# Where VectorE loads its expert register and waits for table steps in the expert tiles, and where the last rows are normed

**Profiler page.** How to read it: one execution, slowest core, us unless ns; L and a number is a source line. 1 busy time by engine, 2 the same in 40 slices (tenths; PEclk the granted TensorE clock), 3 DMA queues, 4 the chain that set the end, 5 groups by cost and what they waited for, 6 DMA issues and landing times.

```text
span 397.5 us, 12415 instructions
## 1 busy us (share of the span) xinstructions
PE 324.4 (82%) x3727; PEld 259.0 (65%) x3727; DVE 269.0 (68%) x834; ACT 225.7 (57%) x550; POOL 234.8 (59%) x354
## 2 busy tenths in 40 slices
PE   7454979898979889797874399999999999999850
PEld 2121556576657556575653299898878999999750
DVE  7454888999999999897547246555565445445842
ACT  2230477798968879585761265555435666665430
POOL 7769150425476867555476246888886555655550
PEclk9755588999989999898885599999999999999995
DMA  5678351665463735120111466767666677768934
GB/s 146 140 208 266 110 161 58 191 116 180 154 184 90 200 112 154 60 62 30 32 36 47 133 192 198 215 184 212 176 184 185 195 210 210 202 203 258 376 111 158
DMA packets 57119, 63.00 MB, mean 158 GB/s; under 512 B 14109, under 2 KB 40116, under 8 KB 56896
## 3 DMA queue, kind: packets, MB, share of 16 engines
q1 hardware_dynamic: 49536, 49.42, 44.3%
q0 software_dynamic: 4320, 8.47, 6.2%
q10 hardware_dynamic: 3200, 4.33, 3.4%
HBM read 37.65 MB, written 11.88 MB: 125 GB/s over the span
## 4 chain that ended last, share of the span: by engine, by line
PE 48%; DVE 27%; issue 6%; DMA 5%; ACT 5%; POOL 4%; SPq 2%; DVEq 2%; ACTq 0%; POOLq 0%
PE smax L1227 13%; PE sexp L1236 13%; DVE shift L1305 10%; PE tail L1052 6%; PE smax L1008 3%; DMA stacks<-result_d 3%; PE feed L983 2%; DVE tmp L1382 2%; PE feed L993 2%; PE heads L1095 2%; DVE probs L1742 1%; ACT probs L953 1%; DMA stacks<-kpart 1%; DVE xs L1830 1%; DVEq L1734 1%
## 5 line engine op out<-in xcount | busy, mean ns | idle before, releaser
L1305 DVE TENSOR_REDUCE shift<-smax 128x4 f32<-128x512 f32 x128 | 85.3, 681 | 13.5 <-PE smax L1008 12.3
L672 POOL DMA_INDIRECT dispatch_d<-rows_out,row_i x64 | 63.0, 984 | 44.8 <-DVE row_i L1440 18.5
L843 ACT ACTIVATE probs<-sexp 128x512 f32<-128x512 f32 x128 | 72.5, 599 | 28.1 <-PE sexp L1016 27.6
L759 POOL DMA_INDIRECT result_d<-y_out,stacks x71 | 71.5, 1007 | 26.7 <-issue 24.7
L1742 DVE TENSOR_TENSOR probs<-smax,b_cols 128x512 f32<-128x512 f32 x71 | 49.1, 692 | 56.0 <-PE smax L1227 41.3
L1227 PE MATMUL smax<-probs,w_ring 128*128 128x128 f32 x568 | 79.9, 285 | 6.0 <-ACT probs L949 4.1
L1236 PE MATMUL sexp<-w_sb,probs 128*128 x568 | 77.1, 279 | 4.6 <-ACT probs L953 4.3
L1227 PEld LDWEIGHTS smax<-probs,w_ring 128*128 128x128 f32 x568 | 70.4, 195 | 11.5 <-issue 10.3
L1236 PEld LDWEIGHTS sexp<-w_sb,probs 128*128 128x128 f32 x568 | 68.9, 191 | 8.8 <-issue 8.2
L953 ACT ACTIVATE probs<-probs 128x512 f32<-128x512 f32 x71 | 44.8, 630 | 49.3 <-DVE probs L1742 48.6
L1008 PE MATMUL smax<-stacks 64*128 64x128 bf16 x512 | 47.6, 235 | 19.1 <-DVE shift L1305 15.1
(11 more groups left out here) (207 smaller groups left out, 519.5 us busy)
## 6 DMA issues: line engine op xcount, KB each, us to landing
w_ring<-w_t_dram SPq DMA_DIRECT2D x71, 256.0 KB, 3.3
stacks<-kpart SPq DMA_DIRECT2D x48, 128.0 KB
stacks<-qpart SPq DMA_DIRECT2D x42, 128.0 KB
stacks<-dispatch_d SPq DMA_DIRECT2D x71, 65.0 KB, 2.8
stacks<-result_d ACTq DMA_DIRECT2D x12, 256.0 KB, 5.8
ctx<-ctx_t_dram SPq DMA_DIRECT2D x8, 256.0 KB, 3.1
w_sb<-w_t_dram SPq DMA_DIRECT2D x8, 256.0 KB
out_dram<-xs SPq DMA_DIRECT2D x8, 256.0 KB, 4.2
```

The costliest lines, as they stand in the source:

```text
L672: nc.gpsimd.indirect_dma_start(out=dispatch_d, out_offset=bass.IndirectOffsetOnAxis(ap=row_i[r % RR][:, k, b:b + 1], axis=0), in_=rows_out ...
L759: nc.gpsimd.indirect_dma_start(out=result_d, out_offset=bass.IndirectOffsetOnAxis(ap=xg[r][:, D + 1:D + 2].bitcast(U32), axis=0), in_=y_ou ...
L843: nc.scalar.activation(dst, sexp[hp][:], ACT.Exp).then_inc(exp_done, 1)
L1305: nc.vector.tensor_reduce(shift4[n % 2][:, hp, 0, 4 * m:4 * m + 4], smax[hp][:], AX.X, ALU.max, negate=True).then_inc(max_taken, 1)
```

**Timings so far.**

- median of 3 runs: 398.02 us (394.52 to 400.34)
- profiled execution, its own time: 399.26 us
- its span in the trace: 397.5 us
- busy share: PE, DVE, ACT, POOL: 82%, 68%, 57%, 59%
- chain that ended last: PE 48%, DVE 27%, issue 6%, DMA 5%
- DVE adds b1 (L1742): x71, 692 ns each, idle before 56.0 us
- DVE adds b2 (L1749): x71, 289 ns each
- ACT gelu (L953): x71, 630 ns each
- w1 load of a tile: 256.0 KB, 3.3 us to landing

**Computes.**

```python
x = x + xattn(layernorm(x), ctx)                    # 32 batches of 128 tokens
xf = layernorm(x).reshape(-1, 128)
top_vals, top_idx = top_k(xf @ router_w.T, 2)       # 8 experts
probs = softmax(top_vals)
for e in range(8):
    w = sum(where(top_idx == e, probs, 0.0), axis=-1)
    h = gelu(xf @ w1[e].T + b1[e])                  # 128 -> 512
    out = out + w[:, None] * (h @ w2[e].T + b2[e])  # 512 -> 128
x = x + out
```

**Patch.** VectorE's order in a tile was: add b1 of tile t, add b2 of tile t-1, `between(t)`, load the register of tile t+1. It is now: add b1, load the register, add b2, `between(t)`. The wait of a link for its own semaphore is taken from behind the link and stands ahead of the next one, as `follow()`. ScalarE norms the rows of round 7 behind the gelu of tile 0, where it did so before tile 0; what depends on these rows is done one tile later.

```diff
-            norm_rows(7, 0)
-            norm_rows(7, 1)
...
                 gelu(t, t % 2)
                 if t:
                     gate_y(t - 1, (t - 1) % 2, (t - 1) % TRING)
-                if t == 2:
+                if t == 0:
+                    norm_rows(7, 0)
+                    norm_rows(7, 1)
+                if t == 3:
                     copy_last()
...
-                if t == 1:
+                if t == 2:
                     turn_last(7)
-                if t == 3:
+                if t == 4:
                     project_router(7, 0)
...
                 table[0] += 1
                 ins.then_inc(table_steps, 1)
+
+            def follow():
+
                 dve.wait_ge(table_steps, table[0])
...
+                follow()
                 link(nc.vector.tensor_tensor(over, ...))
+                follow()
                 link(nc.vector.tensor_reduce(to, over, AX.X, ALU.add))
...
-                if t == 4:
+                if t == 5:
                     copy_last_logits(7)
                     top_first(7)
...
-                if t == 10:
+                if t == 11:
                     pick(7)
-                if t == 11:
                     old_tiles()
...
+            follow()
             dve.wait_ge(bias_loaded, 32)
             before_e, e = None, expert_reg(0)
             for t in range(TILES):
                 add_bias(t, t % 2, e)
+                if t + 1 == FIRST:
+                    follow()
+                next_e = expert_reg(t + 1) if t + 1 < TILES else None
                 if t:
                     sum_y(t - 1, (t - 1) % 2, before_e)
                 between(t)
-                before_e, e = e, (expert_reg(t + 1) if t + 1 < TILES else None)
+                before_e, e = e, next_e
```

More of the change, by code:

```diff
@@ L1762, in between @@
                     row_indices(6)
-                if t == 4:
+                if t == 5:
                     copy_last_logits(7)
                     top_first(7)
-                if t == 5:
+                if t == 6:
                     mark_equal(7, 0)
                     mark_number(7, 0)
-                if t == 6:
+                if t == 7:
                     choose_number(7, 0)
                     choose(7, 0)
-                if t == 7:
+                if t == 8:
                     mask_first(7)
                     top_second(7)
-                if t == 8:
+                if t == 9:
                     mark_equal(7, 1)
                     mark_number(7, 1)
-                if t == 9:
+                if t == 10:
                     choose_number(7, 1)
                     choose(7, 1)
-                if t == 10:
+                if t == 11:
                     pick(7)
-                if t == 11:
                     old_tiles()
```

**Forecast.** TensorE was taken to set the expert tiles' pace, except where VectorE's order holds up table tiles. Gains of 3.7 us there and 1.2 us at the start sum to 4.9 us: 398.0 to 393.2 us, range 389.5 to 397.5.

**Effect.** Change in run time: -1.1%.

| | before | whole change |
|---|---|---|
| median | 397.5 us (394.52 to 400.34, 4 runs) | 392.94 us (391.14 to 394.76, 4 runs) |
| ratio to before, 95% interval | | 0.9889 [0.9843, 0.9936] |
| profiled execution, its own time | 399.26 us | 391.14 us |
| its span | 397.5 us | 389.4 us |
| DVE idle before adding b1 | 56.0 us | 44.4 us |

The kernel is 4.6 us faster in the medians, 1.1%. Not all that differs between two traces is the change.

What follows compares the result with a forecast made beforehand.

Steps and rivals of the forecast that it cites:

- What bounds the table tiles: Expert tiles with VectorE table work: VectorE's order holds them at 2.57 us, against TensorE's pace of about 2.07 us.
- The load runs under the addition: VectorE, table tiles: most of the register load's 0.85 us runs under the bias addition's 0.69 us; tile some 2.1 us.
- The rival: VectorE's register load starts only after the addition ends: table tiles gain nothing, routing tiles grow, some 400 us; no separate chance.
- the table term: Table tiles: 2.5 to 3 us back from ten tiles, 1 us from tiles 11 and 31 together; 3.7 us in the sum.
- The start: Before tile 0: without four ScalarE row activations the first expert matmul starts 1.8 us sooner, 1.2 us of it kept.
- The sum: Whole kernel: 3.7 us plus 1.2 us make 4.9 us, from 398.0 to about 393.2 us.

**Why the prediction was right.**

The prediction said 393.2 us, from 3.7 us in the tiles in which VectorE works on the table (11 to 31) and 1.2 us at the start of the expert part; the median is 392.94 us. The main cause is the register load: its 0.85 us stood alone between VectorE's last table step and the next b1 addition, and now they run under other VectorE work. With that reordering alone the kernel took 391.1 us in one series and 391.8 us in another, against 397.0 and 396.6 us for the kernel before beside them (ratios 0.980 and 0.990; 0.985 and 0.988 by the medians), and tiles 11 to 31 took 42.1 and 41.9 us against 47.9 us.

- **What bounds the table tiles.** The prediction held that TensorE sets the pace at 2.07 us a tile, and that only VectorE's order keeps the table tiles above it. That was right: a table tile went from 2.57 to 2.04 us, and TensorE's full stretch, tiles 39 to 60, stayed at 42.1 and 42.4 us.
- **The load runs under the addition.** Right. With the load order alone the b2 addition starts 0.83 us after the b1 addition starts. The rival, in which the load waits for the addition's end, would give 1.54 us. The Trainium skill, Perfetto Trace Analysis, "DVE / Act Engine Instruction (TENSOR_ADD, Activation, etc)", says that the sequencer pushes an instruction into a wait queue and is then free to decode the next one; by that rule a load behind the addition starts while the addition runs, and the trace agrees.
- **The size of the table term: 3.7 us, mis-sized twice over.** Tile 11 to 31 gained 6.65 us, not 3.7: the early and middle table tiles had been taken as nearly full, and from tile 11 to 20 alone 1.9 us came back, from tile 20 to 31 4.8 us. The prediction did not see what comes behind. SyncE stores eight pads (filler rows behind each expert's rows) ahead of the loads of tiles 28 to 35, and with a pad it needs 3.06 us to issue a tile. Before, the tiles took 2.5 us each while these loads went out, and the lead of the loads lasted; at 2.04 us it does not, and tiles 31 to 39 gave back 1.86 us. 4.8 us were left. Doubling the pad stores of the changed kernel made it 10.3 us slower (403.2 against 392.9 us), which shows SyncE's queue to be the limit there. The sizes are those of two traces. In the seven traces of kernels with the load order or the link waits moved and the pad stores as they were, tiles 31 to 39 took 18.3 to 20.8 us against 16.65 us before, so 1.7 to 4.1 us were given back, and the net gain from tile 11 to 39 was 2.2 to 4.8 us. The Trainium skill, Perfetto Trace Analysis, "What "DMA-bound" means", names the sequencer that issues DMAs as a limit apart from the DMA engines, and gives a track of solid DMA slices as its sign. The trace agrees with the first, with 0.69 of the DMA engines' time used from 285 to 300 us, while SyncE was late. It does not show the sign: SyncE's three slices of some 0.34 us fill 1.0 of the 3.06 us.
- **The start: 1.2 us, not there.** Four activations on ScalarE, which norm the last rows to be routed, were to leave the path of tile 0. With this part alone the kernel took 398.5 us against 397.0 us (ratio 1.0026, interval 0.9998 to 1.0054), and taken out of the whole change it left the time level (0.9921 against 0.9928). The trace read for the prediction was of one kind of execution. There the scale that GpSimd computes for these rows came 2.4 us after tile 0's row load was issued, and the first b1 addition 8.14 us after it. Of the five traces of kernels that norm the rows in that place, one more was such (8.01 us); in the other three the scale came 0.3 to 0.4 us after the load and the addition at 6.0 to 6.2 us, against 5.8 to 6.1 us with the rows normed in tile 0. In such executions the old place costs next to nothing, while the new one makes tiles 0 to 3 longer: 7.7 to 9.2 us in five traces, against 7.0 to 7.4 us in the five with the old place. Part of that goes with TensorE's clock. In the two longest (7.98 and 9.16 us) the granted clock was still 0.50, the lower level of 1.2 GHz, for some 4 and 6 us behind the first b1 addition, and in the other eight traces for some 2 us. The prediction had no term for it.
- **The sum came out partly by luck.** Too little for the table tiles, no give-back and too much for the start made 4.9 us together, and 4.6 us were measured.

Three questions stay open. The 0.980 of one series of the load order alone against 0.990 of the next is more than their traces explain; the trace of the first gains less from tile 11 to 39 (2.2 us) than that of the second (4.3 us). The row load of tile 0, ahead of which VectorE's load order is the same in all kernels, was issued at 219.6 us before, at 217.6 and 217.3 us in the two traces of the whole change, and at 214.9 and 215.6 us in the two of the load order alone. Whether that goes with the kernel or only with the execution, and so whether it is part of the measured gain, no run tests; the kernel before was traced once. And by the traces, the moved link waits take about 1 us more off, beside the load order, in the table tiles (41.9 to 42.2 us in three traces without them, 41.0 to 41.2 us in three with them), which no total resolves.

**What to carry to other kernels.**

A register load, here 0.85 us when it stands alone, is a latency in the instruction order of its engine: put it right behind a long instruction and ahead of work that is not urgent, so that it runs under both, not between the last short instruction and the one that the other engines wait for. When a stage gets faster, work out what every queue that feeds it spends per tile, here SyncE's 3.06 us against TensorE's 2.04 us; a lead that lasted at the old pace may not last at the new one. In a trace this showed as equal distances between SyncE's issues with no waits of its own. Before a gain is read from one trace, ask whether the wait that it removes is there in every execution.

**What was not expected of the hardware.**

Between the traces, and in code that the change does not touch, the end of the attention part moves by microseconds, and the granted clock of TensorE differs ahead of it. From 205 to 210 us, in the windows of the kernel before and then of the changed one (busy time of PE, PEld, DVE, ACT, POOL, then the granted clock):

```profile
205.00:210.00 5.00, 4.06 (x42) 3.24 (x43) 1.06 (x6) 2.50 (x7) 3.78 (x5) 0.58 0.16 53
```

```profile
205.00:210.00 5.00, 3.23 (x19) 2.57 (x17) 3.03 (x15) 2.00 (x7) 3.78 (x5) 0.87 0.15 50
```

In the first, the clock is near the lower of its two levels (1.2 GHz) while TensorE still has attention work, 42 matmuls in the window; in the second it was at 2.4 GHz for most of the window, with 19 matmuls. The last step of attention, the residual addition of the last batch, came at 217.50 and at 213.35 us; over all ten traces it lies between 210.75 and 217.50 us. The clock had fallen to 0.71 at 200 to 205 us in the kernel with the load order and the link waits but without the norm part, too, which again had a late row scale. That the fall of the clock is the cause of the late rows was not isolated by an experiment.
